# Fourteen dummy matmuls between the second K projection and the first V projection

## What was changed

A function issues 14 matmuls of 256 columns from tiles that hold the high part of Wk, into bank 7, with no wait and no signal. Nothing reads what they write, and transpose_max later overwrites it.

```diff
+FILLERS = 14
...
+            def stay_awake(passes):
+
+                for n in range(passes):
+                    nc.tensor.matmul(bank(MAXIMA_BANK)[:, 0:N], w_h["k"][:, 0, 0:P], w_h["k"][:, 0, :], start=True,
+                                     stop=True)
+
...
             for c in range(DK):
                 project_q(0, c)
             project_k(1)
+            stay_awake(FILLERS)
             project_v(0)
             transpose_x(1, XT_BANK[1])
```

## The computation

```python
x = x + xattn(layernorm(x), ctx_768, Wq, Wk, Wv, Wo, bo)   # x (16, 256, 256), context (16, 256, 192)
x = x + ffn(layernorm(x), w_gate, w_up, w_down)            # 256 -> 768 -> 256

def xattn(tokens, context, ...):                           # 16 heads of 16
    Q, K, V = split(tokens @ Wq), split(context @ Wk), split(context @ Wv)
    out = softmax(Q @ K.T * 16 ** -0.5) @ V
    return merge(out) @ Wo + bo

def ffn(x, ...):                                           # integer weights times 1/127
    return (silu(x @ wg.T) * (x @ wu.T)) @ wd.T
```

## Baseline

| | before |
|---|---|
| time, median of 3 runs | 82.46 us (81.95 to 83.05) |
| profiled execution, its own time | 81.39 us |
| its span on the slowest core (core 6) | 79.6 us |
| spans of the 8 cores | 75.2 to 79.6 us |
| TensorE matmul (PE) busy | 70.4 us, 88% |
| TensorE weight load (PEld) busy | 43.6 us, 55% |
| VectorE (DVE) busy | 54.3 us, 68% |
| ScalarE (ACT) busy | 46.2 us, 58% |
| GpSimd (POOL) busy | 38.1 us, 48% |
| PE's share of the chain that ended last | 64% |

### Its profile

The page is one execution under the profiler, slowest core; times in us unless marked ns, Lnnn a source line. Parts: engine busy times, 40 slices in busy tenths (PEclk is TensorE's granted clock), DMA queues, the critical chain, the costliest instruction groups (busy, mean ns, idle before and its releaser), DMA issues.

```text
span 79.6 us, 1637 instructions; the slowest of 8 cores (75.2 to 79.6 us)
## 1 busy us (share of the span) xinstructions
PE 70.4 (88%) x611; PEld 43.6 (55%) x611; DVE 54.3 (68%) x123; ACT 46.2 (58%) x88; POOL 38.1 (48%) x44
## 2 busy tenths in 40 slices
PE   1999599299999979999999999999999989999900
PEld 1999266163353533344345443665788877888400
DVE  4426858854573499988989995395869972495530
ACT  3432476423181797988998899759081664464400
POOL 5975044507008900799999999821003946000000
PEclk9999999975555699999999999999999999999997
DMA  0779982643799513097000000000000000031022
GB/s 2 218 160 209 258 234 106 231 111 123 78 117 176 93 67 132 1 104 101 4 0 4 0 8 0 0 0 0 4 8 0 0 0 0 0 101 39 0 71 69
DMA packets 5385, 5.63 MB, mean 71 GB/s; under 512 B 480, under 2 KB 4704, under 8 KB 5376
## 3 DMA queue, kind: packets, MB, share of 16 engines
q1 hardware_dynamic: 3712, 3.87, 17.2%
q0 software_dynamic: 1376, 1.31, 12.3%
q10 hardware_dynamic: 288, 0.33, 1.2%
HBM read 4.59 MB, written 0.52 MB: 64 GB/s over the span
## 4 chain that ended last, share of the span: by engine, by line
PE 64%; DVE 12%; DMA 6%; ACT 5%; POOL 4%; issue 4%; DVEq 0%; POOLq 0%; ACTq 0%
PE banks L807 12%; PE banks L955 9%; PE banks L878 7%; DMA wk_raw<-in_wk 6%; PE banks L969 5%; PE banks L786 5%; PE banks L765 5%; PE banks L820 4%; PE banks L823 3%; PE banks L891 3%; DVE xn L424 2%; PE banks L754 2%; DVE x L509 2%; DVE stats L400 2%; PE banks L775 2%
## 5 line engine op out<-in xcount | busy, mean ns | idle before, releaser
L473 DVE TENSOR_REDUCE neg_max<-banks 128x2 f16<-128x512 f32 x32 | 21.1, 693 | 6.8 <-PE banks L807 6.8
L655 ACT ACTIVATE probs<-banks 128x1024 f32<-128x1024 f32 x16 | 16.4, 1024 | 0.2 <-PE banks L840 0.2
L807 PE MATMUL banks<-k_stack,q_stack 64*128 64x256 f16 x64 | 13.1, 299 | 0.4 <-ACT q_aug L649 0.4
L840 PE MATMUL banks<-q_aug,k_stack 64*128 64x256 f16 x64 | 12.5, 282 | 0.2 <-ACT q_aug L649 0.2
L328 POOL TENSOR_TENSOR w_sq<-w_sq 128x1536 f32<-128x1536 f32 (+2 forms) x4 | 9.7, 2427 | 0.3
L955 PE MATMUL banks<-xt_h,w 128*128 128x256 f16 x48 | 9.2, 273 | 0.1
L955 PE MATMUL banks<-xt_l,w 128*128 128x256 f16 x48 | 9.2, 273 | 0.0
L878 PE MATMUL banks<-probs,v_pad 128*32 128x256 f32 x128 | 9.0, 386 | 0.1
L649 ACT ACTIVATE q_aug<-banks 128x256 f16<-128x256 f32 x16 | 6.1, 384 | 4.1 <-PE banks L823 4.0
L328 POOL TENSOR_TENSOR w_sq<-w 128x1536 f32<-128x1536 f16 x3 | 8.3, 2752 | 0.2
L977 PE MATMUL banks<-ident 128*128 128x128 f32 x34 | 6.5, 377 | 1.7 <-POOL ones L296 1.7
(11 more groups left out here) (106 smaller groups left out, 126.5 us busy)
## 6 DMA issues: line engine op xcount, KB each, us to landing
x<-in_x SPq DMA_DIRECT2D x2, 256.0 KB, 6.2
wvo_raw<-in_wvo SPq DMA_DIRECT2D x1, 512.0 KB, 8.6
k_stack<-k_h SPq DMA_DIRECT2D x4, 128.0 KB, 2.3
out<-x SPq DMA_DIRECT2D x4, 128.0 KB, 2.5
w<-in_wg POOLq DMA_DIRECT2D x1, 384.0 KB, 7.8
w<-in_wu POOLq DMA_DIRECT2D x1, 384.0 KB, 9.3
w<-in_wd POOLq DMA_DIRECT2D x1, 384.0 KB, 5.1
ctx_raw<-in_ctx_t ACTq DMA_DIRECT2D x1, 256.0 KB, 4.3
```

Of the source, the lines that this page charges most:

```text
L473: nc.vector.tensor_reduce(neg_max[s % NEG_MAXES][:, :, HALF * e], bank(MAX_BANK[e]).rearrange("q (h k) -> q h k", h=NT), AXX, ALU.max, neg ...
L655: nc.scalar.activation(probs[b][:, p].rearrange("k e j q -> k e (j q)"), banks[:, first:first + 2, :], ACT.Exp).then_inc(pair_exp, 1)
L807: last = nc.tensor.matmul(bank(MAX_BANK[e])[:, N * h:N * (h + 1)], q_stack[b][half(e), at(p), P * h:P * (h + 1)], k_stack[b][half(e), at(p ...
L840: last = nc.tensor.matmul(bank(SCORE_BANK[s % 2] + e)[:, N * k:N * (k + 1)], k_stack[b][half(e), at(p), P * k:P * (k + 1)], q_aug[s % AUGS ...
```

## Timing with the edit

The edit saved 3.7% of the run time.

The changed kernel took 78.94 us (median of 4 runs, 78.64 to 79.23), the kernel before 82.2 us in its 4 runs (81.6 to 83.05). The ratio is 0.9627, with a 95% interval of 0.9547 to 0.9706: 3.7% faster.

The account below looks back on a forecast made before the run. The prediction took core 6's half clock after TensorE's 1.54 us gap to set the end: 82.46 - 3.3 = 79.2 us, taken as 79.0 since the median run has more to regain, with 77.9 to 82.2 holding it 8 times in 10.

Parts of the forecast that it names:

- fill the gap and cost next to nothing behind it: Between second K and first V projection: 14 matmuls take 1.54 us, the whole gap, and next to nothing of the path behind.
- The gain was taken from two cores of one trace: At the kernel's end: core 6 gains what parts it from core 0, 79.6 - 76.3 = 3.3 us.
- the runs at 82.46 us: Timed runs before the change, above the 81.39 us of the profiled one, so holding a slow stretch of at least that length.
- no core would drop: After the gap: dummies keep TensorE active enough that no core falls to half clock or ends later than about 76.3 to 77 us.
- The way to the other side: Before the projections: clock already falls, dummies take 3.1 us, V projection 1.5 us later; near 84.0 us; slower by over 2%: 0.06.
- The milder miss: Behind the gap: the fall of the clock is only put off to a later place, and the time stays at 82 us.

## Review

### Why the prediction was right

The main cause: in the kernel before, TensorE idles for 1.54 us ahead of the first V projection, and after that gap about half the cores drop to half clock (a granted clock of 0.50), most for 3.4 us (a short stretch), some for 10 us (a long one). One core with a long stretch sets the time of the whole kernel. The 14 dummy matmuls fill the gap. By the mean clocks of the cores, no core had a long stretch in any of 14 runs of the changed kernel, against 18 of 24 runs of the kernel before, in each of which the slowest core was such a core. Runs of the kernel before with such a core took 81.6 us, those without one 79.3 us; the changed kernel took 78.9 and 79.5 us, the medians of its two comparisons. That dummies in this gap do away with the long stretches is shown. That the gap has to be full for it is not: 14 dummies of 16 columns, which left 1.1 us of it idle, did so too in all of their four runs.

Point by point:

- The forecast was 79.0 us with a range of 77.9 to 82.2; measured were 78.94 us, and 79.48 in a later comparison.
- The dummies were to fill the gap and cost next to nothing behind it. They fit: put at 14 x 0.11 = 1.54 us, they left the V projection where it was. It starts 1.83 us after the last K matmul against 1.82 before. With twice as many it starts 1.45 us later, and 1.15 us of that reach the end, so more would have been too many. Fewer did as well in the time: with 7 dummies the kernel took 79.43 us and with 14 of 16 columns 79.58 us, which four runs of each do not tell apart from the 79.48 us of the changed kernel on that chip. The Trainium skill ("TensorE: Matmul & The Clock Gate", Back-to-back issue gap) gives N/2.4 + 2.5 ns for the distance of isolated matmuls of N columns, which is an estimate of 109 ns for 256 columns at full clock. By that rule the trace agrees: with 28 dummies the first starts at 14.18 us and the V projection at 17.24, 3.06 us or 109 ns for each.
- The gain was taken from two cores of one trace, 79.6 - 76.3 = 3.3 us. Core 0, at 76.3 us, was not the slowest of the cores at full clock that such a gain has to reckon with: the changed kernel's traced execution ends at 76.8 us, so this pair of traces gained 2.8 us. In the medians it came out at 82.2 - 78.94 = 3.3 us in the first comparison and at 81.62 - 79.48 = 2.1 us in the second, in which 2 of 12 runs of the kernel before had no long stretch and 6 of 10 runs of the changed kernel had a core with a short one. None of the first four runs of the changed kernel had one, and the hit to 0.1 us owes something to that luck. The step from two cores to all runs held because a long stretch is common, which one trace could not tell. That the runs at 82.46 us held such a stretch, as the forecast argued from their time, was not recorded for them.
- The forecast took every stretch to be of one kind. There are two prices: against the cores that keep the clock, by the median spans of the kernel before (75.5, 76.8 and 79.6 us), a short stretch costs 1.3 us and a long one 4.1 us. That is why dummies of 16 columns, which leave 1.1 us idle and still let 11 of 32 cores drop (8 cores in 4 runs), took only 79.58 us: their stretches are all short.
- The forecast said that no core would drop. Behind the gap none did in three traces of kernels with it filled (8 cores each). But of the changed kernel's 112 (8 cores in 14 runs), 8 have a mean clock near 0.97, as a short stretch gives it. In two traces of kernels with 7 and 28 dummies such a stretch began at 11.4 to 11.9 us, on the three cores that had waited 2.5 to 2.9 us for the normalized x, and on no core that had waited 2.1 us or less. That the 8 have the same origin is likely, as the gap there is untouched, but those runs have no timeline of it.
- The way to the other side, a clock that falls already at the idle time before the projections, was forecast to cost 1.5 us on top, near 84.0 us. It exists, but on single cores: with 7 dummies the one core that fell there ended 1.8 us behind the next. If the 8 cores above are such cases, they cost the changed kernel about 1 us in the runs that had one: these took 79.41 to 80.49 us, the other four of the ten later runs 78.64 to 79.05. The milder miss, a fall only put off to a later place, did not come in any trace of a kernel with dummies of 256 columns.
- More warm-up matmuls ahead of the transposes of x, with the later gap left open, took 81.46 us and kept the long stretches, on two cores that had waited only 0.16 and 0.24 us for x. So idle time earlier in the kernel is not what brings them.

The Trainium skill ("TensorE: Matmul & The Clock Gate", Part 1: The HAM clock gate) says that the gate of TensorE's clock knows two states, 1.2 and 2.4 GHz, and that activity decides between them. The stretches agree: the granted clock of the traces holds no values but 0.50 and 1.00, mean values between 0.50 and 1.00 appear only in slices that hold a change, and equal matmuls start 0.21 us apart in one state and 0.11 us in the other.

What stays open: why the gap is followed by half clock on some cores and not on others, why some stretches last 3.4 us and others 10 us, and why small dummies were enough to do away with the long ones.

### What to carry to other kernels

When one core of eight ends late, compare the granted clock of the cores before looking for work to remove: a wait of TensorE that cannot be shortened can still be made harmless by matmuls that nobody reads, if there are no more than fit into it. Count them by the distance of starts at full clock; each one too many delays everything behind it (here 1.15 us for 14). Since such a fall is a matter of chance on each core, judge the change by many runs and the clocks of all cores, not by the median of a few.

### What the runs showed of the hardware

- An idle time of TensorE of 1.54 us ahead of the V projection was followed by half clock on 12 of 24 cores in three traces, one of 1.11 us on 4 of 8, one of 0.67 us on none of 8. In the traces the fall came 0.1 to 1.8 us after the V projection had begun, not in the gap, so the idle time that a slow stretch follows has to be looked for some way ahead of it.
- The length of an idle time alone does not decide. Ahead of the first transposes of x, 16 cores in the eight traces waited 1.52 to 2.09 us, about as long as the gap or longer, and none of them fell before that gap; the three that waited 2.52 to 2.85 us all fell.
- The stretches at 0.50 that begin ahead of TensorE's last work in the traces come in two lengths, 3.4 us (13 of those that follow the V projection's gap) and 10.2 us (3 of them), although TensorE is busy all through either. The mean clocks of other runs, 0.957 and 0.906, do not fit these two.
- Where the clock is at half, TensorE looks fully busy (4.00 of 4.00 us with 22 matmuls on core 6 of the kernel before, against 3.58 us with 41 on core 6 of the changed one). The busy share alone would have called the slow core the better used one.
